# Attention scores from bf16 parts, or in fp32 from padded heads

### What is the reference?

```python
h = layernorm(x) * (1 + ca) + sa
x = x + ga * gated_delta_net(h)          # convolutions, scan over 16 chunks, gates, Wo
h = layernorm(x) * (1 + cb) + sb
for e in range(4):                       # one tile of 128 positions each
    xn = layernorm(h[:, 128*e:128*e+128]) * norm_w + norm_b
    m = 128 // 2**e
    q[e] = xn[..., :m] @ q_w[:, :m].T + q_b      # k and v alike
attn = softmax(einsum('bhqd,bhkd->bhqk', q, k) * 128**-0.5)
o = einsum('bhqk,bhkd->bhqd', attn, v)
out[e] = o[e][..., :m] @ o_w[:m, :m].T + o_b[:m]     # padded with zeros, plus h
x = x + gb * out
```

### Which lines change?

The bf16 parts, the stacks, the slots in DRAM and the selection matrices go. The weights of queries and keys are laid out so that a head's 16 features stand at the start of a group of 32 rows: heads 0 to 3 in one layer, 4 to 7 in another. Each group has a spare row 16, which is 1 in the keys (from the bias). The scores are fp32 products of 16 rows, in four row groups of TensorE. The negated maxima are turned by fp32 transposes into that spare row and added to the queries on VectorE; the second scoring then takes 17 rows. The table of lags becomes a table of slots, one for each stage and tile (or chunk), which each engine goes through in order.

```diff
+IN_ORDER = (0, 1, 5, 2, 6, 3, 7, 4)
+HEAD_ROWS = FD + 1
+AT = dict(
+    delta_path=(76, 181, 258, 396),
...
+    project=(324, 402, 483, 603),
+    take_k=(351, 423, 501, 613),
...
+    early_scores=(431, 457, 509, 535, 559, 585),
+    maximum=(450, 456, 495, 501, 528, 540, 554, 565, 578, 584, 604, 608),
...
-        QK_SCALE = float(D) ** -0.25
-        parts = sb("parts", NT * 3 * 2 * P, BF16)
+        Q_SCALE = float(D) ** -0.5
+        keys, queries = sb("keys", 2 * T), sb("queries", T + P)
...
+        PROB_STEPS = [(((0,),), ((1,), (5,)))] * NT + [(((4,),),)] + [(((2,), (6,)), ((3,), (7,)))] * NT
...
+        MAX_JOBS = [(g, 0, 2, 0, 2) for g in range(4)] + [(g, 2, 2 if g < 2 else 1, 0, 2) for g in range(4)] + \
+            [(g, 0, 4 if g < 2 else 3, 2, 1) for g in range(4)] + [(g, 0, 4 if g < 2 else 3, 3, 1) for g in range(4)] + [(0, 4, 1, 0, 4)]
+        EARLY = 12
...
-                def stack(t):
...
-                    for z, to, hs, turned in ((1, low_bank, range(LOWER), "low_turned"), (0, q_bank, range(queries(t)), "q_turned"),
-                                              (1, high_bank, range(LOWER, FH), "high_turned")):
-                        for h in hs:
-                            for r in range(3):
-                                m = pe.matmul(to[:, h % LOWER], pick(z, r, h), parts5[:, t, r, z], start=r == 0, stop=r == 2)
...
+                            layer, rows = int(slot == 0), slice(C * g, C * g + FD)
+                            q = high_queries if layer else tile(low_queries, slot - 1)
+                            ins = pe.matmul(bank[MAX_BANKS[i]][:, P * n * m:P * n * (m + 1)], q[rows], of_keys(layer, first_key, n)[rows], start=True, stop=True)
...
-                    pe.transpose(turned_maxima(g), mm[g][:, 0:32], identb[:]).then_inc(s("max_transposed"), 1)
+                    for slot in range(1, 5 if g == 0 else 3):
+                        m = pe.transpose(cols(maxima_low(g), slot - 1)[rows], mm3[:, slot, rows], ident)
+                    m.then_inc(s("max_turned"), 1)
+                    pe.transpose(maxima_high(g)[rows], mm3[:, 0, rows], ident).then_inc(s("max_turned"), 1)
...
-                            m = pe.matmul(bank[b][:, c0:c0 + P * QT[h]], kst[:, h, P * kt:P * kt + P], qst[:, h, 0:P * QT[h]], start=True, stop=True)
-                            c0 += P * QT[h]
+                            rows, q = head_rows(h, HEAD_ROWS), low_queries if h < 4 else high_queries
+                            for kt in PROB_KEYS[n]:
+                                m = pe.matmul(bank[b][:, c0:c0 + P * QT[h]], of_keys(h // 4, kt)[rows], q[rows, 0:P * QT[h]], start=True, stop=True)
+                                c0 += P * QT[h]
...
-                busy(FILL, 1)
+                pe.wait_ge(s("v2_ready"), NT)
+                busy(FILL, 4)
...
+                for i in LAST_JOBS[0]:
                     maximum(i)
...
+                negate_maxima(0)
+                for i in LAST_JOBS[1]:
                     maximum(i)
+                negate_maxima(1)
+                add_maxima(0)
+                add_maxima(1)
```

More of the change, by code:

```diff
@@ L34 @@
 QT = [sum(FD * h < D >> t for t in range(NT)) for h in range(FH)]
[L36 to L84, removed]
@@ L86 @@
-SCORES_LAG = {1: 26, 2: 26}
-TURNED = (2, 3)
-HIGH_BY_ACT = (3,)
+NW = sum(QT)
+IN_ORDER = (0, 1, 5, 2, 6, 3, 7, 4)
+HEAD_ROWS = FD + 1
+AT = dict(
+    delta_path=(76, 181, 258, 396),
+    delta_stats=(91, 196, 267, 415),
+    hidden=(105, 203, 274, 422),
+    gelu=(111, 209, 281, 428),
+    logits=(132, 228, 301, 449),
+    gate_logits=(142, 243, 310, 461),
+    gate_shift=(150, 275, 318, 467),
+    gate_exp=(152, 278, 321, 470),
+    gate_shares=(156, 282, 325, 474),
+    mix_terms=(163, 290, 336, 479),
+    square_mixed=(182, 312, 359, 497),
+    mix_squares=(191, 319, 368, 506),
+    mixed_rms=(196, 325, 373, 512),
+    mix_norm=(204, 331, 381, 518),
+    project_out=(224, 350, 397, 527),
+    residual=(229, 356, 405, 534),
+    second_norm=(235, 361, 411, 545),
+    second_rstd=(240, 364, 414, 548),
+    second_norm_end=(250, 372, 421, 558),
+    third_stats=(256, 380, 427, 564),
+    third_rstd=(259, 382, 459, 566),
+    third_norm=(272, 388, 469, 573),
+    turn=(282, 394, 475, 577),
+    scale_normed=(315, 398, 479, 581),
+    project=(324, 402, 483, 603),
+    take_k=(351, 423, 501, 613),
+    take_v=(378, 464, 508, 621),
+    take_q=(355, 420, 505),
+    take_last_q=(617,),
+    project_v=(361,),
+    make_first=(1, 6, 21, 75, 79, 146, 172, 177),
+    make_second=(11, 16, 32, 84, 89, 162, 182, 192),
+    take_wu=(17, 22, 39, 90, 95, 168, 188, 201),
+    scan_w=(-1, 36, 50, 63, 94, 114, 127, 151, 167, 198, 219, 244, 285, 309, 354, 381),
+    scan_u=(27, 43, 56, 70, 100, 121, 141, 157, 187, 212, 237, 251, 291, 319, 370, 389),
+    take_u=(24, 40, 53, 67, 98, 118, 131, 155, 180, 202, 222, 248, 288, 316, 366, 387),
+    scan_state=(31, 47, 60, 85, 104, 124, 148, 162, 195, 216, 241, 277, 306, 324, 378, -1),
+    early_scores=(431, 457, 509, 535, 559, 585),
+    maximum=(450, 456, 495, 501, 528, 540, 554, 565, 578, 584, 604, 608),
+    mask_attention=(12,),
+    turn_short=(25,),
+    square_short=(32,),
+    turn_q=(1,),
+    square_q=(8,),
+    sum_q=(18,),
+    norm_q=(25,),
+    temperature=(7,),
+    floors=(33,))
@@ L92 @@
 WARM = (12, 2, 12)
 FILL = 5
-WU_FIRST = 3
 TC = NC // NT
@@ L338, in build, with at_slot @@
         ku = lambda c: bank[7][:, 4 * C + 2 * C * (c % 2):4 * C + 2 * C * (c % 2) + C]
[L340 to L349, removed]
+        def at_slot(slot, stages):
+            for name, stage in stages.items():
+                for n, at in enumerate(AT[name]):
+                    if at == slot:
+                        stage(n)
         cols = lambda ap, t, n=P: ap[:, n * t:n * t + n]
@@ L369, in build @@
[L369 to L378, removed]
@@ L379, in build @@
-        EARLY = JOBS_BEFORE[NT - 1]
-        MAX_BANKS = [(7, 6)[i % 2] for i in range(GROUP_JOBS[0] - 1)] + [5] + [(6, 7)[i % 2] for i in range(GROUP_JOBS[0], GROUP_JOBS[1])]
+        PROB_STEPS = [(((0,),), ((1,), (5,)))] * NT + [(((4,),),)] + [(((2,), (6,)), ((3,), (7,)))] * NT
+        PROB_STEPS = [[[h for hs in of_bank for h in hs] for of_bank in step] for step in PROB_STEPS]
+        PROB_KEYS = [range(t, t + 1) for t in range(NT)] + [range(NT)] + [range(t, t + 1) for t in range(NT)]
+        EXPS_BEFORE = [sum(len(banks) for banks in PROB_STEPS[:n]) for n in range(len(PROB_STEPS) + 1)]
@@ L385, in jobs_in_bank_before, with jobs_of_rows_before @@
             return max((j + 1 for j in range(i) if MAX_BANKS[j] == MAX_BANKS[i]), default=0)
[L387 to L398, removed]
+        def jobs_of_rows_before(i):
+            return sum(MAX_JOBS[j][0] == MAX_JOBS[i][0] for j in range(i))
@@ L404, in build @@
+        head_rows = lambda h, n=FD: slice(C * (h % 4), C * (h % 4) + n)
+        LAST_SLOT = max(at for slots in AT.values() for at in slots)
         HALF_Q = 2 * P
@@ L549, in make_wu @@
                         c = 2 * p + i
+                        if n == 0 and p == 0:
+                            pe.wait_ge(s("inverse_ready"), 1)
+                            pe.wait_ge(s("rhs_ready"), 2)
+                            pe.wait_ge(s("v_ready"), 1)
+                            pe.wait_ge(s("beta_taken"), 1)
                         if p >= 2 and n == 0:
@@ L628, in turn @@
                     pe.transpose(bank[4][:, 0:P], tile(xn, t), ident).then_inc(s("xn_transposed"), 1)
[L630 removed]
+                w2 = fourth[:, FOURTH["wqkv"]].rearrange("p (k d) -> p k d", k=5)
                 def project(t):
                     pe.wait_ge(s("xnT_ready"), t + 1)
[L634 to L642 removed]
@@ L645, in project_v @@
-                def project_v(t):
-                    pe.wait_ge(s("rest1_ready"), t + 1)
-                    if t:
-                        m = pe.matmul(bank[4][:, 3 * P:], tile(xnT, t)[0:NARROW], w_narrow[0:NARROW, 2, :], start=True, stop=True)
-                    else:
-                        pe.matmul(bank[4][:, 3 * P:], tile(xnT, t), w2[:, 2, :], start=True, stop=False)
-                        m = pe.matmul(bank[4][:, 3 * P:], fourth[0:1, FOURTH["ones"]], fourth[0:1, FOURTH["v_b"]], start=False, stop=True)
-                    m.then_inc(s("v2_made"), 1)
@@ L725, in turn_maxima @@
-                def turn_maxima(g):
-                    pe.wait_ge(s("max_split"), g + 1)
-                    if g == 0:
-                        pe.wait_ge(s("identb_ready"), 1)
-                    pe.transpose(turned_maxima(g), mm[g][:, 0:32], identb[:]).then_inc(s("max_transposed"), 1)
-                def scores_by_keys(g, kt):
-                    n = NT * g + kt
+                    if t == 0:
+                        pe.matmul(bank[4], fourth[0:4, FOURTH["qk_b"]], fourth[0:4, FOURTH["of_qk"]], start=True, stop=False)
+                        for z in range(4):
```

(168 more changed lines are left out.)

340 lines of the change are left out of this document (81 added, 259 removed).

### Where does the old version spend its time?

The page is one execution under the profiler, slowest core; times in us unless marked ns, Lnnn a source line. Parts: engine busy times, 40 slices in busy tenths (PEclk is TensorE's granted clock), DMA queues, the critical chain, the costliest instruction groups (busy, mean ns, idle before and its releaser), DMA issues.

```text
span 136.3 us, 4138 instructions; the slowest of 8 cores (131.8 to 136.3 us)
## 1 busy us (share of the span) xinstructions
PE 103.0 (76%) x1715; PEld 74.2 (54%) x1716; DVE 86.2 (63%) x304; ACT 56.5 (41%) x135; POOL 43.6 (32%) x78
## 2 busy tenths in 40 slices
PE   6789999991355854865848984634697988999993
PEld 6767643690354743744635853523495776246772
DVE  0644999999994644188596678658697949112021
ACT  3354111960004524515732944752333231777340
POOL 4134300079988889999000000000037000000000
PEclk9999888888655555555555555555556666688888
DMA  4799987326000000000000112534000000000011
GB/s 126 199 233 305 226 228 225 49 81 149 5 5 5 5 2 5 7 0 5 0 7 0 38 42 48 131 81 98 0 0 2 5 0 0 0 0 5 0 38 38
DMA packets 11842, 8.16 MB, mean 60 GB/s; under 512 B 8432, under 2 KB 10960, under 8 KB 11600
## 3 DMA queue, kind: packets, MB, share of 16 engines
q1 hardware_dynamic: 11536, 7.48, 22.2%
q10 hardware_dynamic: 288, 0.43, 1.1%
HBM read 6.60 MB, written 1.34 MB: 58 GB/s over the span
## 4 chain that ended last, share of the span: by engine, by line
PE 44%; DVE 27%; DMA 12%; issue 9%; ACT 5%; SPq 2%; DVEq 0%
DMA early<-in_taps 5%; DMA shared<-v_padded 4%; PE psum L670 4%; PE psum L744 4%; DVE mx_tile L1348 3%; PE psum L597 3%; DMA v_padded<-paths 3%; PE psum L498 3%; PE psum L541 3%; PE psum L572 3%; PE psum L607 3%; PE psum L749 3%; PE psum L776 2%; DVE prod L1276 2%; PE psum L759 2%
## 5 line engine op out<-in xcount | busy, mean ns | idle before, releaser
L1097 POOL TENSOR_TENSOR base<-h,fourth 128x512 f32<-128x512 f32 x1 | 1.3, 1263 | 36.3 <-DVE h L1315 36.3
L468 PE MATMUL psum<-constants 128*128 128x128 f32 x62 | 10.9, 350 | 1.1 <-POOL constants L1015 1.1
L468 PEld LDWEIGHTS psum<-constants 128*128 128x128 f32 x62 | 10.4, 260 | 1.8 <-POOL constants L1015 1.1
L1348 DVE TENSOR_REDUCE mx_tile<-psum 128x2 f32<-128x512 f32 (+4 forms) x16 | 9.9, 648 | 1.9 <-PE psum L694 1.9
L997 ACT ACTIVATE shared<-psum 128x512 f32<-128x512 f32 (+1 forms) x16 | 8.1, 570 | 5.0 <-PE psum L744 3.0
L694 PE MATMUL psum<-early 96*128 96x128 bf16 (+3 forms) x41 | 7.3, 306 | 3.1 <-DVE mx_tile L1348 1.7
L541 PE MATMUL psum<-shared 96*32 96x16 f32 x256 | 3.7, 212 | 6.6 <-issue 3.6
L581 PE MATMUL psum<-uC,kC 32*32 32x32 f32 x120 | 5.2, 245 | 4.6 <-DVE uC L1216 3.2
L488 PE MATMUL psum<-hT,early 128*128 128x512 f32 (+3 forms) x16 | 8.7, 704 | 0.0
L358 ACT ACT_TABLE_LOAD x6 | 7.7, 1283 | 1.7 <-PEq L1523 1.7
L541 PEld LDWEIGHTS psum<-shared 96*32 96x32 f32 x256 | 3.4, 139 | 7.0 <-issue 7.0
(11 more groups left out here) (245 smaller groups left out, 280.9 us busy)
## 6 DMA issues: line engine op xcount, KB each, us to landing
shared<-in_toep SPq DMA_DIRECT2D x1, 1536.0 KB, 14.0
fourth<-in_fourth SPq DMA_DIRECT2D x1, 1098.0 KB, 16.5
early<-in_taps SPq DMA_DIRECT2D x3, 256.0 KB, 6.5
shared<-v_padded SPq DMA_DIRECT2D x1, 768.0 KB, 6.1
third<-in_third SPq DMA_DIRECT2D x1, 711.5 KB, 10.9
early<-qk_slots SPq DMA_DIRECT2D x3, 192.0 KB, 3.1
qk_slots<-parts SPq DMA_DIRECT2D x4, 96.0 KB, 2.3
second<-in_second ACTq DMA_DIRECT2D x1, 289.0 KB, 4.7
```

The lines of the kernel that those rows point to most:

```text
L468: pe.matmul(bank[to][:, 3 * P:], constants[:, 0:P], constants[:, 0:P], start=True, stop=True)
L1348: dve.tensor_reduce(mx3[:, t - 1, ns[0]:ns[-1] + 1], bank[MAX_BANKS[i]][:, 0:keys * len(ns)].rearrange("p (m k) -> p m k", k=keys), AX, AL ...
```

### How long did it take before?

| | before |
|---|---|
| median of 3 runs | 136.81 us (136.28 to 137.26) |
| profiled execution, its own time | 138.11 us |
| its span, slowest core | 136.3 us (cores 131.8 to 136.3) |
| TensorE busy | 103.0 us, 76% |
| VectorE busy | 86.2 us, 63% |
| ScalarE busy | 56.5 us, 41% |
| GpSimd busy | 43.6 us, 32% |
| chain of waits by engine | PE 44%, DVE 27%, DMA 12%, issue 9%, ACT 5% |

### What did the forecast say?

It took the last tile's way through TensorE and VectorE, then the gapless TensorE tail, as the bound: 136.8 - 5 - 1 + 4 = 134.8 us. It predicted 134.7 us, range 131.0 to 138.8.

### Did it help?

Run time went up by 12.9%.

The changed kernel took 155.67 us (median of 4 runs, 153.96 to 156.36) beside 137.03 us before (4 runs, 136.28 to 137.28). The ratio, which leaves out one run of the changed kernel (156.36 us, one die slower than the other), is 1.129, with a 95% interval of 1.122 to 1.137: slower. 134.7 us was forecast.

What follows compares the result with a forecast made beforehand.

Steps and rivals of the forecast that it cites:

- 1 us saved by the new order: Work ahead of the second scoring and new order of the slots: 1 us gained, an estimate with little behind it.
- The work ahead of the second scoring gets less: Behind the scan, last tile: both `picks` products, splits and stack copies go; projection, one copy, fp32 scores and three maxima remain.
- The second scoring starts near 111 us, 5 earlier: Last tile's way through TensorE and VectorE: second scoring begins near 111 in place of 116.09, 5 us earlier.
- what I allowed for two batches (3.6): Last tile's fp32 scores ahead of the maxima: two batches of some 512 columns, each 1.1 to 1.8 us.
- The tail grows by 4 us: Gapless TensorE tail: head steps add 3.5 us, the second, wider turn 0.5; 4 us given back.
- The steps of heads 0, 1 and 5: In the tail, four steps of these heads grow by some 0.45 us each, two row groups working at once.
- the 0.50 us read for a bf16 product of 512 columns: Tail before the change: price of one bf16 product, set against 1.09 us for an fp32 product of 512 columns.
- The clock stays near 0.81: TensorE's granted clock in the tail, read as 0.81 before the change; 1.09 us per 512 fp32 columns goes with it.
- the strongest way to the other side: Clock in the tail falls to 0.5, 512 columns cost 1.8 us, time ends near 140 us; slower overall had chance 0.25.

### Why was the prediction wrong?

It forecast 134.7 us (its terms add up to 134.8), as 5 us saved ahead of the second scoring, 1 us saved by the new order, and 4 us given back in the tail, which is the stretch from the start of the second scoring to the last product. It came out at 155.67. The main cause is TensorE's clock: the scores are now fp32 products over 16 or 17 rows, and while TensorE runs them its clock, on most cores, stays at 1.2 GHz or falls back to it, so that the four passes of fp32 (0.43 us for 128 columns at 1.2 GHz, beside 0.11 for a bf16 product) and everything between them are done at half speed. With the clock at 1.2 GHz the tail took 31.5 us on one core; on another core of the same execution, with the clock at 2.4, it took 19.6. Neither the fp32 products nor the low clock does it alone. On that core, whose clock was up from 117 us, the fp32 products gave a span of 139.5 us, where the slowest core before had 136.3. And with keys and queries kept in bf16 the kernel took 138.48 us, about as long as the one before (138.06), though its clock stayed at 1.2 GHz until after 122 us on six of eight cores.

The work ahead of the second scoring gets less: right, and too little. The two products against the selection matrices (3.41 and 2.90 us), the splits and the copies are gone. But the first scoring, with queries on the partitions, is now in fp32: it kept TensorE busy for 14.9 us in place of 7.3, and stands on the chain of waits with 9% of the span, some 14 us.

The second scoring starts near 111 us, 5 earlier: this step failed, by 7 us. It started at 118.0, 1.9 later than before. Four terms were mis-sized or missing. The last tile's `xnT` came 1.9 us later than before (1.4 in the median of the eight cores), where the 1 us of the new order stood for a gain. Behind it TensorE's order had 1.65 us of older scores ahead of the projection, and the projection with that of queries and values took 2.0 us ahead of the scores (107.73 to 109.73 in the chain of waits), where I counted 0.77. The scores of the last tile took 3.75 us, beyond the top of what I allowed for two batches (3.6). And the five filling products over 128 rows ahead of the second scoring, which the sum left out, held TensorE until 118.04, though the last addition it waits for had ended at 116.60. All of it was at 1.2 GHz, where in the kernel before the clock first rose between 102 and 106 us, in or right behind the first run of products against the selection matrices (128 rows each). With keys and queries kept in bf16 and nothing else altered, the second scoring started at 111.2 to 114.3 us on the eight cores, in place of 116.9 to 120.2. So the fp32 form of the products, with the clock that it meets, accounts for the loss, and the new table of slots and the new way of the maxima do not.

The tail grows by 4 us: right in size, on a core that has its clock. There it took 19.6 us, and 15.4 before, so 4.2. Two row groups do work side by side: with the clock up, a step of 512 columns in each took 1.14 us, and the same step over 128 rows, one product after the other, 1.99. Its parts were less exact than the total. The steps of heads 0, 1 and 5 grew by 0.59 us (0.55 before), not by 0.45, and the 0.50 us read for a bf16 product of 512 columns is the length of one record, which overlaps the next: 512 and 384 columns together took 0.63 us on the same core at 0.81.

The clock stays near 0.81: this is the step that failed most; on the slowest core it was 0.50 from before the first scoring to 143 us, and the tail took 31.5 us there in place of 17.6. I named a fall to 0.5 as the strongest way to the other side, but priced only the scores at half speed and came to 140 us; the products with the values and the sums slow down as well (a step of the values took 1.07 us at 0.50, 0.63 at 1.00), and so does the first scoring. The median of the times is also above what a core with its clock up shows, since the slowest of eight cores counts, and in every execution some core had a span of 151 us or more at a mean clock of 0.62 to 0.65.

That it hangs on the rows of the products, and not on the waits ahead or on the fp32 passes alone, three runs show. With 24 filling products of 17 rows ahead of the second scoring, without a gap between them for 10 us, the clock stayed at 0.50 on all eight cores (164.71 us); with the five of 128 rows that stand there in the changed kernel it rose on five. With the 24 products over 128 rows it rose on all eight (158.58 us), and fell again on some in the second scoring while TensorE was busy 4.00 of 4.00 us. With the second scoring itself read over all 128 rows, which adds up the scores of four heads, takes away the side by side and doubles its columns, the clock rose and stayed on all eight, and the kernel took 150.64 us, 5.0 less than the changed one. The Trainium skill, in "TensorE: Matmul & The Clock Gate", section "What's actually happening", says that a block sets the clock by how busy the engine has been recently. The runs here agree only in part: at 6.00 busy us of 6.00 the clock stayed at 0.50 for four windows in a row, so the busy time that the profile shows is not enough to tell it.

Four things stay open. Only 16, 17 and 128 rows were tried here, none between. The filling and scoring products all fill 128 columns, and whether rows or the filled share of the array counts was not tried: with keys and queries in bf16, products of 128 rows and 32 columns held TensorE for 4.0 of 6.4 us on one core, and its clock stayed at 0.50. Why one core of the changed kernel kept its clock through the same products in which four others lost it is not shown. And what the start of the second scoring would be with the clock up from 104 us was not tried.

### What carries over to other kernels?

When a change swaps products over many rows for products over few, price the whole stretch at both levels of the clock, not the changed products alone; a busy TensorE with a clock of 0.50 in the windows is the sign. Compare cores of one execution: where the same instructions take 19.6 us on one and 31.5 on another, the granted clock is the first column to read. The packing into row groups was sound (two at once), and yet a second scoring over all rows, one product after the other, was faster by 5.0 us. That run added up the scores of four heads; a kernel that keeps the heads apart in this way, with zeros in the other heads' rows, was not tried.

### What did the runs show of the hardware that was not expected?

The granted clock fell while TensorE had no gap at all: on core 2 of the changed kernel from 1.00 to 0.50 around 130 us, busy 4.00 of 4.00 us in each window. An fp32 product of 512 columns has nearly the same length with 17 rows as with 128. The next two fences show groups by shape (busy us, mean ns of one record, two records to a product), first core 7 of the changed kernel with its clock up, then the second scoring over 128 rows, slowest core; the first products of each ran while the clock was still rising:

```profile
L696 PE MATMUL psum<-queries,keys 17*128 17x512 f32 x8 | 4.3, 633 | 0.0
```

```profile
L696 PE MATMUL psum<-queries,keys 128*128 128x512 f32 x8 | 4.9, 701 | 0.0
```

That agrees with the Trainium skill, "TensorE: Matmul & The Clock Gate", the table under "Why this matters for your kernels": a single product of 32 rows takes the same time as one of 128, and what gains is running several at once. Here that gain was 1.99 us to 1.14 for a step with the clock up, and it was smaller than what the clock took back.
